# Batch 0 of an attention and feed-forward kernel: waits on the up weights split, one row tile of mix finished alone, one residual moved ahead, nine warm-up products

### Which function is being tuned?

```
query  = ctx @ Wq.T + bq                       # 512 x 128, ctx is 512 x 256
key    = ctx @ Wk.T + bk
attn   = softmax(query @ key.T)                # 512 x 512
x      = x + layernorm(x) @ attn.T             # "mix" and "residual"
y      = layernorm(x)
logits = y @ Wgate.T                           # 8 experts, the top 2
rw     = softmax(top2(logits))
out    = x + relu(y @ Wup.T) @ Wdown.T + sum(rw) * (y @ Wexpert)
```

### Which lines change?

Four places change, all in the start and in batch 0. The up product of the first feature tile does its eight products with the high part of the weights first and then waits for the weights' four low parts one by one. Mix finishes the last two quarters of row tile 0 before it begins row tile 1. The expert product waits for one of the two low parts of batch 3's projection before row tile 0, for the other before row tile 1. VectorE does the fourth residual ahead of y's third low part. Nine products of zeros stand at the start where there were ten.

```diff
             def mix_first():
                 pe.wait_ge(attnT0_in[0], 16)
-                for t in (0, 1):
-                    mix_product(t, slice(2 * P, 3 * P))
+                mix_product(0, slice(2 * P, 3 * P))
                 pe.wait_ge(attnT0_in[1], 16)
-                for t in (0, 1):
-                    mix_product(t, slice(3 * P, D)).then_inc(mix_ready, 1)
-                for t in (2, 3):
+                mix_product(0, slice(3 * P, D)).then_inc(mix_ready, 1)
+                for t in (1, 2, 3):
                     mix_product(t, slice(2 * P, D)).then_inc(mix_ready, 1)
...
-                    if b == 0 and t == 0:
-                        pe.wait_ge(qk_split, 6)
+                    if b == 0 and t < 2:
+                        pe.wait_ge(qk_split, 5 + t)
...
             def up(b):
-                if b == 0:
-                    pe.wait_ge(wup_split, KT)
                 for f in range(KT):
...
+                    if b == 0 and f == 0:
+                        pe.wait_ge(wup_hi_ready, 1)
+                        for k in range(KT):
+                            pe.matmul(high(f)[:], wup_hi[:, k, rows], yT[:, k, :], start=(k == 0), stop=False)
+                            pe.matmul(high(f)[:], wup_hi[:, k, rows], yT[:, KT + k, :], start=False, stop=False)
+                        for k in range(KT):
+                            pe.wait_ge(wup_split, k + 1)
+                            mm = pe.matmul(high(f)[:], wup_lo[:, k, rows], yT[:, k, :], start=False, stop=(k == KT - 1))
+                        mm.then_inc(up_ready, 1)
+                        continue
...
-            keep_warm(high(0), 10)
+            keep_warm(high(0), 9)
...
             residual(0, 2)
             y_low(0, 1)
             qk_low(3)
+            residual(0, 3)
             y_low(0, 2)
-            residual(0, 3)
```

### What does the profiler show before the change?

One profiled execution on the slowest core, in us unless ns is written; L12 is line 12 of the kernel. 1 busy time (PEld: TensorE's weight loads), 2 busy tenths in 40 slices (PEclk: granted clock), 3 DMA queues, 4 the chain that ended last, 5 costly groups with the idle time before them and its releaser, 6 DMA issues.

```text
span 201.4 us, 3083 instructions
## 1 busy us (share of the span) xinstructions
PE 196.6 (98%) x1148; PEld 97.0 (48%) x1148; DVE 129.7 (64%) x304; ACT 88.8 (44%) x149; POOL 63.4 (31%) x66
## 2 busy tenths in 40 slices
PE   7999999979999999999999999999999999999995
PEld 2459774434444444454444444454444444544444
DVE  2688999889962368868852459778845692136323
ACT  4589965869800043767600053757600541044000
POOL 1499997854960031200550032100640330000000
DMA  6999985477344205589153207687011149300023
GB/s 221 302 420 289 265 337 106 87 231 146 62 129 184 104 3 104 103 255 144 24 169 143 104 0 107 119 255 148 5 41 63 24 82 106 105 0 0 3 104 104
DMA packets 36735, 26.17 MB, mean 130 GB/s; under 512 B 32240, under 2 KB 32624, under 8 KB 35440
## 3 DMA queue, kind: packets, MB, share of 16 engines
q1 hardware_dynamic: 36720, 25.98, 48.5%
HBM read 13.91 MB, written 4.19 MB: 90 GB/s over the span
## 4 chain that ended last, share of the span: by engine, by line
PE 89%; DVE 8%; ACT 1%; issue 0%
PE big L279 26%; PE big L280 26%; PE big L281 26%; PE big L486 2%; DVE wup_lo L825 1%; DVE stats L808 1%; PE big L335 1%; DVE y_hl L819 1%; DVE x L805 1%; PE big L500 1%; DVE row_max L743 1%; PE big L285 1%; DVE qk_lo L737 1%; PE big L449 1%; PE big L390 1%; PE big L451 1%
## 5 line engine op out<-in xcount | busy, mean ns | idle before, releaser
L618 ACT ACTIVATE x<-x,neg_mean 128x512 f32<-128x512 f32 x16 | 11.5, 721 | 62.2 <-DVE neg_mean L814 62.2
L995 POOL TENSOR_TENSOR rstd<-var,minus_half 128x1 f32<-128x1 f32 x16 | 12.7, 791 | 55.9 <-DVE neg_mean L814 55.7
L983 POOL TENSOR_TENSOR xT_lo<-xT_sb,xT_hi 128x1024 f16<-128x1024 f32 x8 | 16.9, 2131 | 32.8 <-ACT xT_hi L566 32.8
L869 DVE SCALAR_TENSOR_TENSOR base<-big,base 128x512 f32<-128x512 f32 (+2 forms) x18 | 11.4, 632 | 23.8 <-PE big L281 23.8
L280 PE MATMUL big<-attnT,xT_hi 128*128 128x512 f16 (+2 forms) x88 | 26.3, 314 | 0.0
L281 PE MATMUL big<-attnT,xT_lo 128*128 128x512 f16 (+2 forms) x88 | 26.3, 314 | 0.0
L279 PE MATMUL big<-attnT,xT_hi 128*128 128x512 f16 (+2 forms) x88 | 26.2, 314 | 0.0
L279 PE MATMUL big<-wdown_hi,hT_hi 128*128 128x512 f16 (+2 forms) x72 | 25.2, 355 | 0.0
L280 PE MATMUL big<-wdown_lo,hT_hi 128*128 128x512 f16 (+2 forms) x72 | 25.2, 355 | 0.0
L281 PE MATMUL big<-wdown_hi,hT_lo 128*128 128x512 f16 (+2 forms) x72 | 25.2, 355 | 0.0
L279 PE MATMUL big<-yT,wup_hi 128*128 128x512 f16 x64 | 24.3, 379 | 0.8 <-DVE wup_lo L825 0.8
(11 more groups left out here) (133 smaller groups left out, 338.2 us busy)
## 6 DMA issues: line engine op xcount, KB each, us to landing
x_sb<-in_x SPq DMA_DIRECT2D x4, 1024.0 KB, 5.2
out<-base SPq DMA_DIRECT2D x15, 256.0 KB, 2.4
xT_sb<-in_xT SPq DMA_DIRECT2D x3, 1024.0 KB, 4.9
ctx_sb<-in_ctxT SPq DMA_DIRECT2D x4, 512.0 KB, 4.8
wexpg<-in_Wexpg SPq DMA_DIRECT2D x1, 1040.0 KB, 11.9
xT_sb<-in_xT SPq DMA_DIRECT2D x2, 512.0 KB, 7.5
wup<-in_WupT SPq DMA_DIRECT2D x1, 1024.0 KB, 13.4
wdown<-in_WdownT SPq DMA_DIRECT2D x1, 1024.0 KB, 9.3
```

The source lines that it names most:

```text
L618: nc.scalar.activation(x2[:, t, :], x2[:, t, :], ACT.Identity, bias=neg_mean2[:, b, t:t + 1]).then_inc(x2_centred, 1)
L869: nc.vector.scalar_tensor_tensor(out=base[:, t, cols], in0=to[:, cols], scalar=1 / W_SCALE**2, in1=base[:, t, cols], op0=ALU.mult, op1=ALU ...
L983: nc.gpsimd.tensor_tensor(xT_lo[:, half, :], xT_sb[:, half, :], xT_hi[:, half, :], ALU.subtract).then_inc(xT_split, 1)
L995: nc.gpsimd.tensor_tensor(rstd2[:, b, t:t + 1], var2[:, b, t:t + 1], minus_half[:, 0:1], ALU.pow).then_inc(rstd2_ready, 1)
```

### How fast was the old version?

| what | value |
|---|---|
| time, median of 3 runs | 203.59 us (203.10 to 203.77) |
| time of the profiled execution | 203.16 us |
| span of the profiled execution | 201.4 us |
| TensorE matmul busy | 196.6 us (98%) |
| VectorE busy | 129.7 us (64%) |
| ScalarE busy | 88.8 us (44%) |
| GpSimd busy | 63.4 us (31%) |
| chain that ended last: TensorE, VectorE | 89%, 8% |
| transposing DMA of y in batch 0, issue to landing, median | 3.0 us |
| VectorE idle before the first residual of batch 0 (L805) | 0.31 us |

### Faster or slower?

About level: a run takes 0.30% less time than it did.

| what | before | after |
|---|---|---|
| time, median of 22 runs each | 203.49 us (202.89 to 203.88) | 202.76 us (202.31 to 203.46) |
| time of the profiled execution | 203.16 us | 203.18 us |
| span of the profiled execution | 201.4 us | 201.4 us |
| TensorE matmul busy | 196.6 us | 196.8 us |

The ratio is 0.9970, 95% interval 0.9961 to 0.9979: 0.73 us less, between 0.43 and 0.79 us by the interval. It is faster; the forecast was 202.0 us, 1.6 us less. The profiled execution of the changed kernel is one of its slower ones, so its whole span says nothing about the gain; distances inside it do.

What follows compares the result with a forecast made beforehand. TensorE was taken to bound the kernel, as work plus gaps. Savings of 0.17 + 0.43 + 1.0 + 0.1 = 1.7 us, less 0.1 for the third tile, gave 1.6 us: 202.0 us, range 201.3 to 202.9.

Steps and rivals of the forecast that it cites:

- Nine products of zeros: At the start: the first projection starts about 0.17 us earlier, of which the clock's rise leaves about 0.1 us.
- time is its work plus its gaps: From about 5 us on, TensorE issues nearly without a gap, so its batch 0 gaps over 0.1 us count as kernel time.
- the split wait of the expert product: Before batch 0's first expert product: the looser wait on the fourth projection's low part removes a 0.17 us TensorE gap.
- the low up weights waited for one by one: Before up: earlier low weights, and eight high products (1.7 us) run ahead of the first, remove a gap of about 1.0 us.
- The residual ahead of y's third low part: Batch 0 on VectorE: y's fourth tile comes earlier, removing TensorE's 0.43 us gap before the last gates.
- About a microsecond earlier: How much sooner y's fourth low part, at 37.47 us before, was to come on VectorE.
- Mix's first row tile alone: Finishing that tile alone gives VectorE at most 0.3 us, which helps margins but is no TensorE gap itself.
- The third expert tile: Its transpose arrives near 38.6 us, asked for at about 38.8; possible loss 0 to 0.4 us, counted as 0.1.
- the strongest way to the slower side: Pause after nine warm-up products keeps the clock low until about 10 us: 1.9 us lost, 203.9 us; slower had chance 0.05.

### Why was the prediction wrong?

**Faster, for the reason of one step out of four.** The change was forecast to save 1.6 us, to 202.0 us; it saved 0.73 us, to 202.76 us. The gaps of TensorE were read rightly, and nearly all of them closed. What closing them is worth was read wrongly.

**The step that failed: "time is its work plus its gaps".** TensorE was 98% busy, and the sum took every gap of batch 0 as time of the kernel. Behind these gaps stands a join, a place where TensorE needs another engine's result: down needs the low part of all four hidden tiles (relu(y @ Wup.T) in four tiles of 128 features; the low parts are `hT_lo` in the profile), and VectorE delivered the last of them at 56.27 us, 0.15 us before TensorE came to it at 56.42. Down follows VectorE by 0.14 us where VectorE is last. The two were level, and an earlier TensorE could only wait there. That is what it did: counted from one and the same step, the low part of batch 3's projection, up starts 1.36 us earlier in the changed kernel and down only 0.38 us, with TensorE idle for 0.82 us on VectorE. With TensorE's three changes alone (mix's first row tile alone, the split wait of the expert product, the low up weights waited for one by one) the kernel took 203.30 us, as before (ratio 0.9995, interval 0.9982 to 1.0008). This join, not a cost of the change, is the main cause of the small gain: with the change in place and VectorE's last hidden low part done ahead of two additions, the wait is gone and the kernel takes 202.13 us (ratio 0.9925, interval 0.9903 to 0.9946). The same edit on the kernel before brings nothing (203.33 us, ratio 1.0008, interval 0.9993 to 1.0022), since there TensorE is last. The prediction looked at which gap TensorE had, and not at what the next join after it waits for; the row to read was the end of `hT_lo` against the start of down.

**The residual ahead of y's third low part: right direction, half the size.** "About a microsecond earlier" was the estimate for y's fourth low part; 0.38 us were measured. This is nearly all of the gain that reaches the end, because that tile heads the chain of maxima, low up weights, attention and hidden tiles on VectorE and ScalarE: moved alone it made the kernel 202.67 us (ratio 0.9973, interval 0.9959 to 0.9987). It also brings TensorE to down earlier, since up in the kernel before waits for these low up weights: with the residual moved alone up starts 0.39 us earlier, counted in the same way. The order gives 0.75 us up to ScalarE's centring of the tile. Of that 0.36 us go because GpSimd's power for this tile takes 1.04 instead of 0.55 us, as it now runs beside y's third low part on VectorE. All eight traces agree: of 128 such powers, of one column each, the 68 that start beside a low part of y take 0.99 to 1.05 us and the other 60 take 0.54 to 0.55 us, and with the third low part moved behind the first maxima it took 0.55 us in the fourth tile as well. The Trainium skill says in "SBUF — State Buffer", section "Who interferes with whom", that a VectorE instruction with two SBUF inputs contends with a GpSimd instruction that reads SBUF, and that the order of issue decides who is blocked. The trace agrees: the low part has two such inputs and starts at 35.49, the power starts 0.10 us later and ends 0.5 us late; the residual and the maxima, which read at most one tile from SBUF, run beside the same power without making it longer. With the third low part moved the kernel took 202.72 us all the same, because y's fourth low part (0.92 instead of 0.75 us) and the low up weights (3.08 instead of 2.90 us) then ran longer beside GpSimd's scaling of the down weights, and TensorE waited for the third tile's transpose.

**Mix's first row tile alone: "at most 0.3 us" for VectorE** was right as a bound; 0 to 0.2 us arrive. In three traces without that edit the low part of batch 3's projection starts 3.80 to 3.81 us after that projection begins on TensorE, in five with it 3.60 to 3.83 us. In the changed kernel's own trace the lead is lost whole: the chain there runs from the arrival of batch 3's context over ScalarE and GpSimd, and GpSimd's power for the first tile stands behind the context's low part. Together with the 0.38 us this makes 0.4 to 0.6 us; the runs gave 0.43 to 0.79 us.

**The third expert tile**, whose transpose comes later by the new order, was priced at up to 0.4 us of loss. It lost next to nothing: in the changed kernel it starts 0.12 us after the last product of the gates ahead of it (39.35 against 39.23 us), where it was 0.02 us before.

**Nine products of zeros** were to give 0.1 us, or, as the strongest way to the slower side, to cost 1.9 us by a late clock. The loss is not there: with ten put back the changed kernel takes 202.81 us against 202.76. Whether 0.1 us was won these runs can't tell, since their intervals are 0.2 to 0.3 us wide to each side. The late rise in the changed kernel's trace does not come from the count alone: the changed kernel with y's third low part moved, with nine products and a pause of 0.22 us behind them, had the higher level from its first projection product on, and a kernel with ten, the kernel before with the residual moved alone, had the lower level up to 7.12 us.

### What carries over to other kernels?

A gap on the busiest engine is worth its length only as far as that engine is also the last to arrive at the next join. Before adding gaps up, go to the next place where this engine needs another's result, and compare the two arrival times there: 0.15 us between them was here the whole room for a gain of 1 us. Where two chains arrive together, shorten both in one change, and test each alone only to learn which is last; when moving an instruction on VectorE, look also at what GpSimd will be running beside it.

### What did the runs show of the hardware?

TensorE's clock rises to its higher level at times that lie over a microsecond apart in these traces, with nothing changed ahead of the rise. Two kernels with ten products of zeros and the same first projection, TensorE's timeline; first the kernel before with the residual moved alone, then that with TensorE's changes alone:

```profile
5.42 0.63 PE L335 MATMUL big<-ctx_hi,wqk_hi 128*128 128x512 f16 x1
5.84 0.63 PE L335 MATMUL big<-ctx_hi,wqk_lo 128*128 128x512 f16 x1
...
6.70 0.59 PE L335 MATMUL big<-ctx_hi,wqk_lo 128*128 128x512 f16 x1
7.12 0.38 PE L335 MATMUL big<-ctx_hi,wqk_hi 128*128 128x128 f16 x2
7.34 0.59 PE L335 MATMUL big<-ctx_lo,wqk_hi 128*128 128x512 f16 x2
```

```profile
5.36 0.38 PE L335 MATMUL big<-ctx_hi,wqk_hi 128*128 128x512 f16 x1
5.57 0.38 PE L335 MATMUL big<-ctx_hi,wqk_lo 128*128 128x512 f16 x1
...
6.44 0.59 PE L335 MATMUL big<-ctx_lo,wqk_hi 128*128 128x512 f16 x2
```

In the first, products start 0.42 to 0.43 us apart (1.2 GHz) up to 7.12 us, in the second 0.22 us apart (2.4 GHz) from the first on, and the low product starts 0.9 us earlier. The profile's own line of the granted clock shows full speed all through in both; the distance between starts is what tells the levels apart here. The early rise did not last as a lead: in the second kernel TensorE then stands 0.39 us at 8.91 us for a part of the context from GpSimd, and batch 3's projection starts at 28.61 us, in the first at 28.70 us. The Trainium skill, "TensorE: Matmul & The Clock Gate", Part 1, calls the rise "run-variable". The traces agree: between none and four projection products are slow among the five kernels with ten products of zeros, and as many among the three with nine. How much of the 1 us by which executions of one kernel differ (202.89 to 203.88 before) comes from this was not isolated. For comparing two traces it means that absolute times must not be compared before the offset from the start is taken out.
